# Two copies of chosen up weights on two engines, issued one pair earlier and at another place in each engine's order

**Profile.** The page is one execution under the profiler, slowest core; times in us unless marked ns, Lnnn a source line. Parts: engine busy times, 40 slices in busy tenths (PEclk is TensorE's granted clock), DMA queues, the critical chain, the costliest instruction groups (busy, mean ns, idle before and its releaser), DMA issues.

```text
span 447.6 us, 8561 instructions
## 1 busy us (share of the span) xinstructions
PE 383.3 (86%) x2886; PEld 270.4 (60%) x2886; DVE 332.1 (74%) x744; ACT 186.0 (42%) x435; POOL 247.5 (55%) x344
## 2 busy tenths in 40 slices
PE   6778977899999987888889769898889999899874
PEld 5556766778766654555558656776654555455543
DVE  3768999763476987788822885786667999999991
ACT  3363975213455566666536132454351122212120
POOL 5556668436777877765227787542042546554542
PEclk9798999989999999999969995999969999999998
DMA  6997978634279978544434442331000000000000
GB/s 226 272 275 212 203 180 191 193 84 101 73 191 258 287 202 243 173 137 144 143 108 149 133 133 77 121 95 51 1 1 0 0 12 14 12 12 1 12 12 23
DMA packets 71529, 53.25 MB, mean 119 GB/s; under 512 B 39068, under 2 KB 64823, under 8 KB 71485
## 3 DMA queue, kind: packets, MB, share of 16 engines
q1 hardware_dynamic: 66864, 44.28, 36.3%
q0 software_dynamic: 4608, 8.41, 6.8%
q10 hardware_dynamic: 12, 0.00, 0.0%
HBM read 42.18 MB, written 14.68 MB: 127 GB/s over the span
## 4 chain that ended last, share of the span: by engine, by line
PE 32%; DVE 28%; issue 18%; POOL 14%; ACT 4%; DVEq 2%; DMA 1%; SPq 0%; POOLq 0%; ACTq 0%
PE psum L1405 7%; POOL arena_dn L742 4%; PE psum L1623 3%; PE psum L1640 3%; POOL mx_w L745 3%; PE psum L1424 3%; PE psum L1416 2%; DVE arena_dn L1247 2%; PE psum L1707 2%; PE psum L1681 2%; PE psum L1796 2%; POOL arena_up L680 2%; DVE arena_up L1307 2%; DVEq L363 2%; PE psum L1808 1%
## 5 line engine op out<-in xcount | busy, mean ns | idle before, releaser
L626 POOL DMA_INDIRECT shared<-h_dram,tok_u x60 | 63.5, 1058 | 17.9 <-issue 16.2
L1738 PE MATMUL psum<-arena_dn 128*128 128x512 f32 x128 | 57.1, 598 | 3.2 <-ACT arena_dn L896 3.2
L742 POOL TENSOR_TENSOR arena_dn<-arena_dn 128x512 f32<-128x512 f32 x16 | 20.3, 1271 | 45.6 <-DVE arena_dn L1212 45.6
L1738 PEld LDWEIGHTS psum<-arena_dn 128*128 128x128 f32 x128 | 23.7, 190 | 31.3 <-issue 26.3
L680 POOL DMA_INDIRECT arena_up<-ys_dram,slot_u x32 | 31.3, 979 | 13.0 <-issue 7.8
L1405 PE MATMUL psum<-ident,arena_up 128*128 128x128 f32 x144 | 26.0, 299 | 14.5 <-DVE arena_up L1045 5.9
L1640 PE MATMUL psum<-arena_dn,h1T 64*64 64x256 f32 x256 | 35.5, 397 | 1.2 <-ACT h1T L867 1.2
L1405 PEld LDWEIGHTS psum<-ident,arena_up 128*128 128x128 f32 x144 | 17.6, 151 | 24.7 <-DVE arena_up L1045 8.6
L1416 PE MATMUL psum<-h1T,shared 128*128 128x256 f32 x128 | 31.2, 392 | 1.2 <-ACT arena_up L773 1.2
L1833 PE MATMUL psum<-arena_dn,mx_w 128*128 128x256 f32 x128 | 30.1, 389 | 0.4 <-ACT mx_w L906 0.3
L1405 PE MATMUL psum<-ident,mx_w 128*128 128x128 f32 x128 | 20.8, 293 | 10.0 <-POOL mx_w L745 8.8
(11 more groups left out here) (239 smaller groups left out, 949.4 us busy)
## 6 DMA issues: line engine op xcount, KB each, us to landing
ys_dram<-stage SPq DMA_DIRECT2D x32, 256.0 KB, 2.8
arena_up<-in_L_ffn_wg_dram SPq DMA_DIRECT2D x8, 512.0 KB, 5.5
arena_up<-in_L_ffn_wu_dram SPq DMA_DIRECT2D x8, 512.0 KB, 6.9
arena_dn<-in_L_ffn_wd_dram SPq DMA_DIRECT2D x64, 64.0 KB
va_dram<-stage SPq DMA_DIRECT2D x8, 256.0 KB, 4.6
kT_dram<-stage SPq DMA_DIRECT2D x8, 256.0 KB, 3.0
arena_dn<-in_L_ffn_wd_dram SPq DMA_DIRECT2D x2, 1024.0 KB, 8.4
arena_dn<-in_L_ffn_wd_dram SPq DMA_DIRECT2D x4, 512.0 KB, 8.2
```

The source lines that it names most:

```text
L626: pool.indirect_dma_start(out=xg_at(n)[:, b, :], out_offset=None, in_=h1_dram[:, :], in_offset=bass.IndirectOffsetOnAxis(ap=tok_u[:, 2 * n ...
L742: pool.tensor_tensor(haF[h], haF[h], heF[h], ALU.subtract).then_inc(sem("hint"), 1)
L1738: ins = pe.matmul(bank[2 * part + h][:, :], xTF[n % 2][:, c, :], mx_gu[:, c, lo:lo + HW], start=(c == 0), stop=(c == C - 1))
```

**Starting point.**

| | us |
|---|---|
| time, median of 3 runs (lowest, highest) | 449.55 (444.57, 479.42) |
| the profiled execution's own time | 449.34 |
| its span | 447.6 |
| busy in the span: PE, DVE, ACT, POOL | 383.3, 332.1, 186.0, 247.5 |
| chosen pairs, 170 to 226 us: idle of PE before L1623, ended by DVE L1257 | 10.9 |
| mean granted TensorE clock of the profiled execution | 0.947 |

**Computes.**

```python
topk_scores = topk_scores / topk_scores.sum(axis=-1, keepdims=True)
comb = jnp.zeros((n, E)).at[jnp.arange(n)[:, None], topk_idx].set(topk_scores)
g = jax.nn.silu(jnp.einsum('nd,edf->nef', flat, wg))
u = jnp.einsum('nd,edf->nef', flat, wu)
routed = jnp.einsum('ne,nef,efd->nd', comb, g * u, wd)
```

**Patch.** In both engines the copies of a chosen pair's up weights are issued two pairs ahead rather than one, and at a later place in the iteration: on VectorE behind the gate's product of the pair, on ScalarE behind silu and the copy of the turned rows. The number of copies and the two buffers stay as they are.

```diff
@@ ScalarE @@
             for k in range(-1, NP + 2):
-                if NPS <= k + 1 < NP:
-                    up_copies(k + 1)
                 if 0 <= k < NP:
                     act.wait_ge(sem("gu"), k + 1)
                     reach(act, sem("hb"), k - 1)
...
                     act.copy(xgT[n % 2].rearrange("p b c n -> p (b c n)"), bank[n % 2][:, :]).then_inc(sem("xgT"), 1)
+                if NPS <= k + 2 < NP:
+                    up_copies(k + 2)
                 n = k - 2
                 if n >= 0:
                     act.wait_ge(sem("mo_y"), n + 1)
@@ VectorE @@
                 if 0 <= n - OVER - 1 < 4:
                     over_sum(n - OVER - 1)
-                if NPS <= n + 1 < NP:
-                    up_copies(n + 1)
                 if n < NP:
                     dve.wait_ge(sem("sgb"), n + 1)
                     reach(dve, sem("hT_ps"), n - 1)
                     dve.tensor_tensor(hb[n % 2], bank[2 + n % 2][:, 0:4 * F].rearrange("p (b n f) -> p b n f", b=2, n=2)[:, :, 1, :],
                                       sgb[n % 2], ALU.mult).then_inc(sem("hb"), 1)
+                if NPS <= n + 2 < NP:
+                    up_copies(n + 2)
                 if n < 4:
                     comb_sums(n)
```

**Forecast.** The prediction took VectorE's order of work to set the pace in the chosen pairs. Savings of 2 + 0.5 = 2.5 us from 449.55 us gave 447 us, range 443 to 452 us.

**Outcome.** Change in run time: +0.66%.

| | before | changed |
|---|---|---|
| median of 26 runs each (lowest, highest), us | 448.55 (442.53, 479.42) | 449.64 (447.19, 454.17) |
| ratio, 95% interval | | 1.0066 (1.0036 to 1.0095) |
| the profiled execution's own time, its span, us | 449.34, 447.6 | 452.01, 450.3 |
| busy in the span: PE, DVE, ACT, POOL, us | 383.3, 332.1, 186.0, 247.5 | 385.0, 332.1, 184.0, 246.8 |
| 170 to 226 us: idle of PE before L1623, ended by the product of VectorE | 10.9 | 5.1 |

The kernel did not become faster; if anything it became slightly slower, and how much is less sure than the interval says. The ratio leaves out runs more than 1.5% above the fastest of their own kernel, and the fastest run of before (442.53) is so low that this drops 11 of its 26 runs against 2 of the changed kernel's; the medians of all runs differ by 1.09 us, 0.24%.

The account below looks back on a forecast made before the run.

Parts of the forecast that it names:

- VectorE sets the pace: In the chosen pairs TensorE waits for VectorE's product before each up product, 10.9 us over 15 pairs.
- The bare address load: VectorE, every other pair: address load delaying the copies would run beside the product, saving 0.2 to 0.3 us in 8 pairs.
- The stall beside GpSimd's rescale: VectorE, other pairs: 0.86 us copy stall stays; product ahead of the copies gains 0 to 0.2 us, at most 1.5 us.
- Nothing behind the stage to take it back: After the chosen pairs: nothing would undo the 2.5 us saved, so 449.55 us becomes 447 us.
- ScalarE's copies delay its later copies out of PSUM by under a microsecond: ScalarE, copies moved behind the turned rows: delay under a microsecond, with no one expected to wait.
- The way to the other side: Strongest opposing case: ScalarE's mid-iteration copies hold up hidden rows for the down product, 0.3 us in 16 pairs, 452 us.

**Why the prediction was right or wrong.**

The main cause of the measured outcome is SyncE's queue. It issues four loads of 64 KB at run-time addresses, a store and a load of addresses for every chosen pair, which takes at least 3.59 us a pair, one after the other. The kernel before took 3.72 us a pair, only 0.13 us a pair above this second limit, which shows in no wait (and with the queue's occasional slower issues its mean round was 3.72 us as well). The change brought the other engines to 3.44 us a pair, below it. The pairs then ran ahead until the down products waited for their weights, 0.5, 0.7, 1.0, 1.3, 2.1 and 1.1 us before the last six, and the experts ended when the queue let them. From silu of pair 14 (ScalarE's step, shortly ahead of the chosen pairs, which begin with 16) to the first matmul behind the experts it took 71.41 us, against 70.97 before. With the four loads made one of the same bytes, at a fixed address, this stretch was 64.53 us with the change and 68.45 without it, and the times 443.05 and 446.55 us. The Trainium skill, page "Perfetto Trace Analysis", section "What 'DMA-bound' means", names such a case: a kernel can be bound on the sequencer that issues its DMAs, whose track is then solid with DMA slices that are not data movement. The trace agrees: the row of loads and stores is solid from the first chosen load to the last, and the same bytes in a quarter of the issues end the waits.

Point by point:

- "VectorE sets the pace": right for the pace of the pairs. The waits of PE before the up product fell from 10.9 to 5.1 us, and 15 pairs took 51.55 us where they had taken 56.14. But it was not VectorE alone: with VectorE's half of the change they took 53.84 us, with ScalarE's half 54.95, and the prediction gave ScalarE's half nothing. And it is wrong as a statement of what sets the end.
- The bare address load, 0.2 to 0.3 us in 8 pairs, about 2 us: right in mechanism. With VectorE's half alone 15 pairs gained 2.3 us, close to the forecast; with both halves 4.6. The idle time ahead of the unstalled copies fell from 0.99 to 0.39 us, and two pairs together from 7.34 to 6.88 us. Part of the 0.60 us is a load that became shorter, 0.81 to 0.53 us. That alone gained nothing: with one down load a pair and the old order VectorE's load took 0.53 us too and the idle time 0.70, and two pairs still took 7.34 us.
- The stall beside GpSimd's rescale stays: right, 1.36 us for two copies against 1.35. What the product gained by going ahead of it, forecast as 0 to 0.2 us a pair, cannot be told apart in the 0.46 us. The Trainium skill, page "SBUF — State Buffer", section "SBUF: two separate sides", says that VectorE in a two-port mode and GpSimd take one pair of ports as an exclusive lock, for the whole instruction. The trace agrees with that: one copy of the two takes 1.14 to 1.16 us in place of 0.29 where it runs beside the 1.04 to 1.09 us rescale, and ends within 0.15 us of its end.
- "Nothing behind the stage to take it back": this is the step that failed. The limit was not behind the stage but beside it, in SyncE's queue, which was not looked at because no engine waited for it. The count of its issues, 4 x 0.61 + 0.58 us and the load of addresses, against 3.72 us a pair would have shown a queue that is hardly ever free. The end of the experts stood 7.66 us behind its last load, and in no kernel came closer than 5.3, so its slack was 2.3 us. That caps what faster pairs can gain at half of the 4.6 us that they did gain, and a later first load and a longer row of loads took the rest.
- ScalarE's copies delay its later copies out of PSUM by under a microsecond, and no one waits for these: missed, once, at the start. The result rows of pair 12 wait for the first copies of up weights, in all four kernels with the new place 0.6 to 1.5 us longer than in the four without, and their store and then the first load of down weights wait for them.
- The way to the other side, ScalarE's copies holding up the hidden rows by 0.3 us in each of 16 pairs, 452 us: not so. In the middle of the stage no down product waited, and with ScalarE's half alone the stretch was 71.2 us, not the 76 that this would make of it. That the time still came out near the forecast is luck: the gain that it added up was there, twice over, and was taken back where it saw nothing.

What stays open: of the 0.24% to 0.66% that the kernel became slower, the stretch of the stage accounts for 0.44 us, 0.1%, and one profile of each kernel does not resolve that much. Within it 1.5 us are the later first load, and 1.25 us are single issues of 0.8 to 1.6 us on SyncE in place of 0.5 to 0.6, which came at other places in each profile, with and without the change; what lengthens them was not found. That the loss is more than 0.1% rests on the timed runs alone. Ahead of the stage the profiles differ by more: silu of pair 0 came between 116.6 and 120.1 us in the eight of them.

**What to carry to other kernels.**

Before crediting a faster pace, add up what each queue has to issue per round, SyncE's too, and compare it with the new pace and not with the old one: here the limit stood 3.5% below the old pace and showed in no wait. Where a queue's row is solid, take issues off it; starting the loads one pair earlier here moved the wait to the buffers that the stores free. And in an engine that works in order ask which later transfer hangs on the instruction that moved work now stands ahead of.

**What the runs showed of the hardware that was not expected.**

The load of expert numbers from `eid_row` into registers costs at least 0.30 us on SyncE, 0.48 on ScalarE and 0.52 on VectorE, and often more (one line of the trace per kernel and engine: shortest, median, longest ns). VectorE in the kernel before, then in the changed one, then both engines with VectorE's half alone:

```profile
L363 DVEq TENSOR_LOAD <-eid_row x16: 520/800/1181, 164.3 to 220.2; - x16
```

```profile
L363 DVEq TENSOR_LOAD <-eid_row x16: 520/524/1411, 165.0 to 217.2; - x16
```

```profile
L363 DVEq TENSOR_LOAD <-eid_row x16: 521/696/1284, 162.8 to 217.3; - x16
L363 ACTq TENSOR_LOAD <-eid_row x16: 483/638/1217, 163.6 to 217.4; - x16
```

Two engines that load at once do not explain it: with ScalarE's half alone the loads of ScalarE and VectorE overlap in nearly every pair, and their medians are 498 and 532 ns. What the long ones have in common is SyncE. In the eight traces 60 loads of ScalarE or VectorE had SyncE's issue of the first of a pair's four down loads fall on their first 0.48 us, and 54 of them took over 0.6 us; of the other 196, 17 did. With one down load a pair and no address load on SyncE VectorE's median in the kernel before falls from 800 to 525 ns. Whether the issue itself or SyncE's own address load just ahead of it does this, no run shows. So the change of place also changed which loads meet: 10 of VectorE's 16 before, 2 in the changed kernel, 8 with VectorE's half alone. That half kept a pace of 3.69 us over pairs 18 to 28 where both halves had 3.44; that the longer loads are the reason is likely and not shown. The very first loads of the changed kernel, 1.70 us on ScalarE and 1.41 on VectorE, ran side by side with none of SyncE's down loads near; the first down load came 0.7 us later there than with ScalarE's half alone (4.95 against 4.24 us behind silu of pair 14).

At the end of the experts the granted clock also fell further (windows; us, busy and instructions of PE, PEld, DVE, ACT, POOL, then the clock). Before, then changed:

```profile
230.00:240.00 10.00, 9.71 (x54) 8.48 (x55) 1.45 (x3) 5.12 (x10) 5.37 (x6) 0.79 0.27 82
```

```profile
230.00:240.00 10.00, 8.19 (x32) 5.71 (x31) 0.00 (x0) 3.27 (x6) 2.10 (x3) 0.50 0.40 131
```

Behind the waits before the last down products PE ran all ten microseconds at the lower of its two levels (0.50, 1.2 GHz), and the last two down products took 1.97 us each in place of 1.08; before, only the last one did.
